# Batch 0 of a node sweep in two halves, with a start-up order of its own

### What is the reference?

```python
def _layernorm(x, axis=-1, eps=1e-05):
    m = jnp.mean(x, axis=axis, keepdims=True)
    v = jnp.var(x, axis=axis, keepdims=True)
    return (x - m) / jnp.sqrt(v + eps)

def _L0_gnn_ref(h, edge_index, edge_weight, edge_attr, mlp_w1, mlp_b1, mlp_w2, mlp_b2, lin_w, lin_b):
    W = jax.nn.relu(edge_attr @ mlp_w1 + mlp_b1) @ mlp_w2 + mlp_b2
    src, dst = edge_index
    messages = W * h[dst]
    agg = jax.ops.segment_sum(messages, src, num_segments=h.shape[0])
    return (h + agg) @ lin_w + lin_b

h = jnp.maximum(_layernorm(x, axis=-1), 0.0)     # x: 100000 x 128 float32
x = x + _L0_gnn_ref(h, (src, dst), edge_weight, edge_attr_50, ...)   # 25000 edges
```

### What was edited?

VectorE works off all steps that prepare lin_b before it waits for x. Batch 0 then has two chains of eight tiles each: the first starts after the statistics of the first eight tiles and shares VectorE with the statistics of the other eight; the second shares it with the first tiles of batch 1. Each chain has its own square root on ScalarE. The norms of quads 0 and 1 wait for the first chain alone. TensorE no longer waits for lin_b and lin_w ahead of its first transposes, and ScalarE and TensorE have a written-out order for batch 0, in which the first product and the first eviction come before the transposes and norms of quad 2. From batch 1 on nothing is changed.

```diff
@@ -154,6 +154,11 @@
         sd_ready = sem("sd_ready")
         rstd_ready = sem("rstd_ready")
         stats_ready = sem("stats_ready")
+        first_chain = sem("first_chain")
+        first_stats = sem("first_stats")
+        first_var = sem("first_var")
+        first_sd = sem("first_sd")
+        first_rstd = sem("first_rstd")
         hn_by_pool = sem("hn_by_pool")
         hn_by_act = sem("hn_by_act")
         turned = [sem(f"turned{q}") for q in range(QUADS)]
@@ -341,7 +346,10 @@
             def norm(b, q):
 
                 s = b % XSLOTS
-                pool.wait_ge(rstd_ready, b + 1)
+                if b == 0 and q < QUADS // 2:
+                    pool.wait_ge(first_rstd, 1)
+                else:
+                    pool.wait_ge(rstd_ready, b + 1)
                 if b:
                     pool.wait_ge(turned[q], b)
                 for k in range(QUAD - POOL_NORM[q], QUAD):
@@ -431,8 +439,6 @@
         @block.tensor
         def _(pe):
             pe.wait_ge(const_made, 2)
-            pe.wait_ge(lin_b_ready, QUAD - 1)
-            pe.wait_ge(loaded, PREP)
 
             def turn(b, q):
                 pe.wait_ge(hn_by_act, b * QUADS + q + 1)
@@ -486,7 +492,16 @@
 
             turn(0, 0)
             turn(0, 1)
-            node_step(0, True)
+            pe.wait_ge(lin_b_ready, QUAD - 1)
+            pe.wait_ge(loaded, PREP)
+            lin(0, 0)
+            turn(0, 2)
+            lin(0, 1)
+            turn(0, 3)
+            turn(1, 0)
+            lin(0, 2)
+            turn(1, 1)
+            lin(0, 3)
             with pe.Fori(0, ROUNDS) as i:
                 for b in range(1, XSLOTS + 1):
                     node_step(i * XSLOTS + b, True)
@@ -599,7 +614,10 @@
 
             def norm(b, s, q, between=lambda: None):
 
-                act.wait_ge(rstd_ready, b + 1)
+                if isinstance(b, int) and b == 0 and q < QUADS // 2:
+                    act.wait_ge(first_rstd, 1)
+                else:
+                    act.wait_ge(rstd_ready, b + 1)
                 for k in range(QUAD - POOL_NORM[q]):
                     if k == QUAD - POOL_NORM[q] - 1:
                         between()
@@ -608,9 +626,28 @@
                                                 bias=chain[:, s, 7, t:t + 1], scale=chain[:, s, 6, t:t + 1])
                 last.then_inc(hn_by_act, 1)
 
-            root(0, 0)
+            H = BATCH // 2
+
+            def first_root():
+                act.wait_ge(first_var, 1)
+                nc.scalar.activation(chain[:, 0, 5, 0:H], chain[:, 0, 4, 0:H], ACT.Sqrt, scale=1.0 / D).then_inc(first_sd, 1)
+
+            def second_root():
+                act.wait_ge(var_ready, 1)
+                nc.scalar.activation(chain[:, 0, 5, H:], chain[:, 0, 4, H:], ACT.Sqrt, scale=1.0 / D).then_inc(sd_ready, 1)
+
+            first_root()
             norm(0, 0, 0)
+            second_root()
             norm(0, 0, 1)
+            relu_quad(0, 0)
+            norm(0, 0, 2)
+            relu_quad(0, 1)
+            norm(0, 0, 3, lambda: root(1, 1))
+            norm(1, 1, 0)
+            relu_quad(0, 2)
+            norm(1, 1, 1)
+            relu_quad(0, 3)
 
             def node_step(i, s, last):
                 b = i * XSLOTS + s
@@ -648,7 +685,6 @@
                                                 scale=chain[:, PAIR0 + gm // 2, 6, c:c + 1])
                 last.then_inc(e_hn, 1)
 
-            node_step(0, 0, False)
             with act.Fori(0, ROUNDS) as i:
                 for b in range(1, XSLOTS + 1):
                     node_step(i + b // XSLOTS, b % XSLOTS, False)
@@ -737,14 +773,14 @@
 
 
 
-            def chain_steps(n, h, b, done, var_sem, sd_sem, rstd_sem):
+            def chain_steps(n, h, b, done, var_sem, sd_sem, rstd_sem, lo=0):
 
                 STEPS = 8
 
                 def after(k):
                     dve.wait_ge(done, b * STEPS + k)
-                st = stat[:, h, 0:n, :]
-                c = lambda r: chain[:, h, r, 0:n]
+                st = stat[:, h, lo:lo + n, :]
+                c = lambda r: chain[:, h, r, lo:lo + n]
 
                 def halves():
                     nc.vector.tensor_tensor(c(1), st[:, :, 1], st[:, :, 4], ALU.subtract).then_inc(done, 1)
@@ -845,22 +881,36 @@
 
 
             steps = prep_steps()
-            early = len(steps) // 2
-            for step in steps[:early]:
+            for step in steps:
                 step()
-            for t in range(BATCH):
-                if t % (BATCH // 2) == 0:
-                    dve.wait_ge(first_loaded[t // (BATCH // 2)], 16)
-                bn(0, t)
-                if t < len(steps) - early:
-                    steps[early + t]()
             for k in range(1, QUAD):
                 on().tensor_copy(lb_sel[:, k, :], lb_sel[:, 0, :]).then_inc(lin_b_ready, 1)
+            H = BATCH // 2
+            dve.wait_ge(first_loaded[0], 16)
+            for t in range(H):
+                ins = nc.vector.bn_stats(stat[:, 0, t, :], xs[:, 0, t, :])
+            ins.then_inc(first_stats, 1)
+            dve.wait_ge(first_stats, 1)
+            halves = chain_steps(H, 0, 0, first_chain, first_var, first_sd, first_rstd)
+            halves[0]()
+            dve.wait_ge(first_loaded[1], 16)
+            bn(0, H)
+            halves[1]()
+            bn(0, H + 1)
+            halves[2]()
+            bn(0, H + 2, H + 3)
+            for k in range(3, 7):
+                halves[k]()
+                bn(0, H + 1 + k)
+            halves[7]()
             dve.wait_ge(stats_ready, 1)
-            for step in chain_steps(BATCH, 0, 0, chain_step, var_ready, sd_ready, rstd_ready):
-                step()
+            rest = chain_steps(H, 0, 0, chain_step, var_ready, sd_ready, rstd_ready, H)
+            rest[0]()
             dve.wait_ge(x_loaded[1], 16)
-            bn(1, *range(BATCH))
+            for k in range(1, 8):
+                rest[k]()
+                bn(1, k - 1)
+            bn(1, *range(7, BATCH))
             dve.wait_ge(stats_ready, 2)
             for step in chain_steps(BATCH, 1, 1, chain_step, var_ready, sd_ready, rstd_ready)[:3]:
                 step()
```

### Where does the old version spend its time?

The page is one execution under the profiler, slowest core; times in us unless marked ns, Lnnn a source line. Parts: engine busy times, 40 slices in busy tenths (PEclk is TensorE's granted clock), DMA queues, the critical chain, the costliest instruction groups (busy, mean ns, idle before and its releaser), DMA issues.

```text
span 749.1 us, 14408 instructions
## 1 busy us (share of the span) xinstructions
PE 559.3 (75%) x3649; PEld 417.2 (56%) x3649; DVE 563.6 (75%) x2566; ACT 481.2 (64%) x1154; POOL 612.6 (82%) x651
## 2 busy tenths in 40 slices
PE   2999999999999999999999999999999200000000
PEld 2888878878878878888566555655566200000000
DVE  7899999999999999999799999999999200000000
ACT  4799999999999999999677777777777000000000
POOL 4688888888888888888388888888888888888883
PEclk9999999999999999999999999999999555555555
DMA  8599899989989999996566666666676444434432
GB/s 318 181 338 336 337 339 334 342 330 343 340 329 353 330 342 337 331 347 205 158 113 114 113 122 119 119 113 113 118 124 115 51 36 36 36 35 35 35 34 18
DMA packets 79306, 147.39 MB, mean 197 GB/s; under 512 B 9623, under 2 KB 60492, under 8 KB 66990
## 3 DMA queue, kind: packets, MB, share of 16 engines
q1 hardware_dynamic: 44574, 121.26, 46.0%
q0 software_dynamic: 34704, 25.85, 24.7%
HBM read 69.67 MB, written 77.40 MB: 196 GB/s over the span
## 4 chain that ended last, share of the span: by engine, by line
PE 50%; POOL 19%; DVE 16%; issue 10%; ACT 1%; DVEq 1%; DMA 1%; SPq 0%; POOLq 0%
PE ps L456 24%; POOL out_dram L390 18%; PE ps L441 15%; DVE eqs L891 7%; PE ps L447 7%; DVE stat L874 3%; PE ps L469 1%; PE ps L528 1%; ACT hne L645 1%; DVE xs L917 1%; DVE stat L799 1%; PE ps L512 1%; PE ps L521 1%; DVEq L874 1%; DMA xs<-x_dram 1%
## 5 line engine op out<-in xcount | busy, mean ns | idle before, releaser
L390 POOL DMA_INDIRECT out_dram<-xdst,sidx x196 | 304.9, 1555 | 70.1 <-issue 54.3
L607 ACT ACTIVATE hn<-xs,chain 128x128 f32<-128x128 f32 x539 | 231.8, 486 | 1.2 <-DVE chain L786 1.2
L355 POOL DMA_INDIRECT xdst<-x_dram,dst_i x196 | 192.3, 981 | 33.0 <-issue 33.0
L456 PE MATMUL ps<-lw_sb,hT 128*128 128x128 f32 x1568 | 214.1, 280 | 0.0
L456 PEld LDWEIGHTS ps<-lw_sb,hT 128*128 128x128 f32 x1568 | 192.9, 194 | 4.2 <-issue 1.2
L799 DVE BATCH_NORM_STATS2 stat<-xs 128x6 f32<-128x128 f32 x784 | 178.0, 274 | 1.8 <-DMA xs<-x_dram 1.8
L794 DVE TENSOR_TENSOR xs<-ps,xs 128x512 f32<-128x512 f32 x196 | 134.2, 685 | 12.5 <-PE ps L447 5.0
L441 PE MATMUL ps<-ident,hn 128*128 128x128 f32 x784 | 127.9, 287 | 13.9 <-POOL hn L349 12.9
L349 POOL TENSOR_SCALAR hn<-xs,chain 128x128 f32<-128x128 f32 x245 | 110.0, 452 | 21.1 <-DVE chain L786 13.5
L441 PEld LDWEIGHTS ps<-ident,hn 128*128 128x128 f32 x784 | 86.2, 143 | 64.6 <-issue 53.6
L891 DVE SCALAR_TENSOR_TENSOR eqs<-ps,srcg,before 128x384 bf16<-128x384 f32 x196 | 116.8, 607 | 0.0
(11 more groups left out here) (103 smaller groups left out, 511.4 us busy)
## 6 DMA issues: line engine op xcount, KB each, us to landing
xs<-x_dram SPq DMA_DIRECT2D x48, 1024.0 KB, 7.3
out_dram<-xs SPq DMA_DIRECT2D x48, 1024.0 KB, 5.2
y_dram<-xdst SPq DMA_DIRECT2D x49, 256.0 KB, 2.6
xs<-attr_t_dram SPq DMA_DIRECT2D x49, 100.0 KB
xdst<-x_dram,dst_i POOLq DMA_INDIRECT x196
out_dram<-xdst,sidx POOLq DMA_INDIRECT x196, 3.3
xs<-x_dram SPq DMA_DIRECT2D x2, 512.0 KB, 4.3
out_dram<-xs SPq DMA_DIRECT2D x4, 256.0 KB
```

The lines of the kernel that those rows point to most:

```text
L355: nc.gpsimd.indirect_dma_start(xdst[:, t, :], None, x, bass.IndirectOffsetOnAxis(ap=dst_i[:, t:t + 1], axis=0)).then_inc(gathered_early if ...
L390: nc.gpsimd.indirect_dma_start(out, bass.IndirectOffsetOnAxis(ap=sidx[:, t:t + 1], axis=0), xdst[:, t, :], None, compute_op=ALU.add).then_ ...
L456: last = nc.tensor.matmul(ps[:, QUADS + q, k * P:(k + 1) * P], hT[:, q, k * P:(k + 1) * P], lw_sb[:, :], start=(q % 2 == 0 and k == 0), st ...
L607: last = nc.scalar.activation(hn[:, q, k, :], xs[:, s, t, :], ACT.Identity, bias=chain[:, s, 7, t:t + 1], scale=chain[:, s, 6, t:t + 1])
```

### How long did it take before?

| what | value |
|---|---|
| median of three runs | 749.44 us (749.28 to 749.45) |
| the profiled execution's own time | 750.96 us |
| its span in the profile | 749.1 us |
| busy shares of the span: TensorE, VectorE, ScalarE, GpSimd | 75%, 75%, 64%, 82% |
| busy in the first 23.00 us: TensorE, VectorE, ScalarE, GpSimd | 9.14, 16.06, 11.37, 11.64 us |
| busy from 100 to 340 us: TensorE, VectorE, ScalarE, GpSimd | 239.99, 234.97, 218.90, 211.50 us |
| mean granted TensorE clock from 0 to 23 us, and from 100 to 340 us | 1.00, 1.00 |
| GpSimd's gathers (196): mean busy time, idle ahead of them in total | 981 ns, 33.0 us |
| GpSimd's scatters (196): mean busy time, idle ahead of them in total | 1555 ns, 70.1 us |

### What happened to the run time?

The kernel needs nearly the same time, 0.46% less.

| | before | after |
|---|---|---|
| median of six runs each | 749.45 us (749.28 to 750.18) | 745.67 us (745.07 to 746.10) |
| the profiled execution's own time | 750.96 us | 746.06 us |
| its span | 749.1 us | 744.3 us |

The ratio is 0.9954 with a 95% interval of 0.9944 to 0.9965, so the change takes 2.6 to 4.2 us away; the medians differ by 3.8 us. In the experiments further down, the runs of the kernel before lie in two groups, of which the smaller is 2 to 3 us quicker (of 28 runs on one chip six took 746.95 to 747.56 us, the others 748.80 to 750.01), while 13 runs with the changed start, with and without idle products ahead of it, all took 745.07 to 746.66 us.

What follows compares the result with a forecast made beforehand. The prediction took GpSimd to pace the node stage, its start held by batch 2's scales behind TensorE's batch 0. Between 1.2 and 2.2 us left, it took 1.9 us: 749.4 - 1.9 = 747.5 us, range 746.4 to 749.0.

Steps and rivals of the forecast that it cites:

- GpSimd paces the stage and the end moves with its first norm of batch 2: Node stage: GpSimd sets the pace from 28.16 us, 6.98 us a batch; the end moves with its getting batch 2's scales.
- TensorE's run of products would begin near 13.4 us instead of 15.93: Batch 0 on TensorE: with the first chain ending at 9.7 instead of 11.36 us, the gapless run starts 2.5 us sooner.
- the chain of the second eight tiles, later than the single chain had been, would cost nothing: Batch 0 on VectorE: the second chain ends near 12.6 us, but TensorE does not need it before 16 us.
- a late load as the strongest way to a slower kernel: Batch 1's load lands late, quad 2 and batch 1's scales slip two to three us, about 750.3 us; slower 0.06.
- TensorE's pace would rise near 24.9 us as before, or earlier only by as much as the work moved: Last quad's product, batch 0: about 1.2 us left if the rise keeps its clock time, 2.2 us or more if it moves.
- beyond 2.2 us VectorE's statistics for batch 2 would bind: Ahead of batch 2's scales: at a gain of 2.2 us or a little more, VectorE's statistics begin to bind.
- The floor named for GpSimd, about 24 us: Ahead of batch 2 in the node stage: GpSimd itself would be free at about 24 us.

### Why was the prediction wrong in size and right in place?

The measured gain (3.8 us by the medians) comes from GpSimd's idle time ahead of batch 2, 4.35 us in the traced execution, which fell away. It fell away because TensorE worked through batch 0 both earlier and, from 14.8 us on instead of 24.9, at its quick pace; the pace is the part that the forecast missed. GpSimd paces the node stage with four gathers and five norms in a row, 6.98 us a batch before and 6.97 after. It had to wait for the scales of batch 2, which VectorE makes behind the last product of batch 0. That product ended at 26.95 us before and at 21.69 us after.

- That GpSimd paces the stage and the end moves with its first norm of batch 2: right. The norm moved from 28.16 to 23.84 us, the first scatter from 369.94 to 365.47 us.
- That TensorE's run of products would begin near 13.4 us instead of 15.93: right, it was 13.09 us.
- That the chain of the second eight tiles, later than the single chain had been, would cost nothing: right. It ended at 12.2 us, behind a wait of 0.74 us for the load of batch 1. The forecast had named a late load as the strongest way to a slower kernel, with a slip of two to three microseconds, which did not come: GpSimd's first norm of batch 1 came at 16.79 us, before at 16.88.
- That TensorE's pace would rise near 24.9 us as before, or earlier only by as much as the work moved, so that 1.2 to a little over 2.2 us would be left at the last product: this step failed. The pace rose at about 14.8 us, 10 us sooner. The same stretch of work, from the start of the run to the last product of batch 0, took 26.95 - 15.93 = 11.02 us before and 21.69 - 13.09 = 8.60 us after. So of the 5.26 us at that product 2.84 us are the earlier start and 2.42 us the pace, and of the sum 4.32 us could be used, up to GpSimd's own floor. A pace that rises so much earlier than the work moves was in no term of the sum.
- That beyond 2.2 us VectorE's statistics for batch 2 would bind: wrong. Behind the change VectorE has no wait for a product from 17.2 us on, and its chain of batch 2 ends at 23.64 us, 4.4 us sooner than the 28.06 us of before and 0.2 us before GpSimd takes the norm without a wait:

```profile
23.49 0.15 DVE L822 SCALAR_TENSOR_TENSOR chain<-chain 128x16 f32<-128x16 f32 x1
```

The floor named for GpSimd, about 24 us, was right.

The main cause was tested from both sides. With the kernel before kept as it was, except that idle products (`ident` times itself) filled TensorE's waits up to its first product of batch 0, eight products took 1.15 us at 16.31 us, GpSimd's wait shrank from 4.35 to 0.38 us in the traced executions, and the median fell from 750.01 to 746.66 us (ratio 0.9962, 0.9951 to 0.9974). With the changed kernel kept as it was, except that idle products made batch 0 longer on TensorE, the time was 748.60 us and not to be told from the kernel before (ratio 0.9996, 0.9980 to 1.0012). The second test shows that the end of TensorE's work on batch 0 carries the gain, and not what share of it the pace has: the earlier start at a slow pace was not measured by itself. Start and pace do not add up, since both draw on the same wait.

All eight traced executions bear out that path, each by its own times (us; the wait is GpSimd's, ahead of its first norm of batch 2):

| kernel | last product of batch 0 ends | wait | that norm starts | time of the execution |
|---|---|---|---|---|
| before | 26.95 | 4.35 | 28.16 | 750.96 |
| before, with 23 idle products, after which the pace fell again | 26.27 | 3.91 | 27.49 | 750.67 |
| changed, but with the old order of ScalarE and TensorE | 23.99 | 1.87 | 25.38 | 747.02 |
| changed, with batch 0 made longer by idle products | 23.98 | 1.77 | 25.17 | 747.70 |
| before, with the new order alone | 22.62 | none | 24.78 | 746.38 |
| before, with 34 idle products, after which the pace held | 22.81 | 0.38 | 24.10 | 745.68 |
| changed | 21.69 | none | 23.84 | 746.06 |
| changed, with 18 idle products ahead of its first products | 21.32 | none | 23.47 | 745.14 |

Where GpSimd waited, its norm came 1.2 to 1.4 us behind the last product, and in all eight the time of the execution is 721.6 to 723.2 us more than the start of that norm.

The parts of the change do not act alike. Batch 0 in two chains of eight tiles with the old order of ScalarE and TensorE gave no gain that shows (748.95 us, ratio 0.9998): TensorE starts early and then stands still for 2.73 us. The new order alone, behind one chain of 16 tiles, gave 2.0 us by the medians (747.45 against 749.45 us; 0.6 to 2.5 us by the interval). The two chains add to the order because they bring the scales of batch 1 to GpSimd at 16.79 instead of 17.72 us; this accounts for 0.9 of the 1.8 us between the two medians, and what the rest is was not traced.

What TensorE did before its pace rose can be read in the traces: 2.07 us of transposes, a gap of 0.95 us and nearly 9 us of gapless work in the kernel before; 1.09 us, a gap of 0.45 us and 2.6 us of gapless work in the changed one. What sets the moment stays open. The gaps alone do not: with two chains and the old order there was a gap of 2.73 us, and the pace rose at 18.6 us in the one execution traced. The page "TensorE: Matmul & The Clock Gate" of the Trainium skill (Part 1, What's actually happening) says that the gate's monitor does not restart with a kernel, so the moment varies between runs. No run here shows that: the times of the kernel before do vary, from 746.95 to 750.01 us on one chip, but no kernel here was traced twice.

### What carries over to other kernels?

Look for the engine that has no idle time over a long stage, even if another one's row is full (here TensorE's, 239.99 of 240 us), and ask which single wait last held it; what a change of the start can be worth is about that wait, here 4.35 us, beside the 4.8 us by which the two traced spans differ. Where TensorE's first work is on that path, take its duration at the slow pace and at the quick one as two separate cases, and put the gap-free order of its first work on the list beside an earlier start. Idle products in TensorE's waits are a cheap trial of what the pace is worth, if the trace shows that the quick pace lasted: with 23 of them it did not and the time stayed at 749.27 us, with 34 it did and the time was 746.66 us.

### What did the runs show of the hardware that was not expected?

TensorE's pace had two levels at the start, 1.92 and 1.06 us for the same eight products, and where the profile shows a granted clock of 0.50 (from 15 to 20 us, in the kernel before with 23 idle products ahead of its first transposes), the products take the 1.92 us of the 1.2 GHz level. The page "TensorE: Matmul & The Clock Gate" (Part 1, What's actually happening) of the Trainium skill has the same two levels, set by how busy the engine has been; the rows agree on the levels. But the column is no witness ahead of the first change that the profile records: in the kernel before, eight products take 1.92 us at 20.55 us with a granted clock of 1.00 in the window from 20 to 25 us. The same page of the Trainium skill (Seeing it yourself) warns not to trust the recorded clock events fully, and this case agrees; durations of equal products are the safer measure.

A quick pace was lost quickly: with those 23 idle products the engine was quick at 9.22 us (ten instructions in 1.38 us), stood still for 1.87 and 0.50 us around four transposes of 0.65 us, and took 1.12 us for the next four. With 34 idle products, ten instead of five of them ahead of the first transposes and four behind the second, the idle times there were 0.75, 0.50 and 0.51 us, and the transposes stayed at 0.66 us.
